# Eight-core graph attention: the second chunk of x is issued after the weights' arrival, and TensorE runs 18 instead of 8 filler products

### What is the reference?

```python
def reference(x, adj, W, a):              # x 4096x128 f32, adj 4096x4096 int32 (1 in 256 set)
    ht = (x @ W).reshape(4096, 4, 32).transpose(1, 0, 2)
    src = einsum('hnd,hd->hn', ht, a[:, :32, 0])
    tgt = einsum('hnd,hd->hn', ht, a[:, 32:, 0])
    e = src[:, :, None] + tgt[:, None, :]
    e = where(e >= 0, e, 0.01 * e)
    e = where(adj[None] > 0, e, -9e15)
    h_prime = einsum('hnm,hmd->hnd', softmax(e, -1), ht)
    return layernorm(x + h_prime.transpose(1, 0, 2).reshape(4096, 128))
```

### What does the change do?

SyncE waits for the weights' semaphore between its issues of x's first and second chunk, so chunks 2 to 5 and the load of the core's own rows are issued behind it. Independently of that, TensorE runs 18 products of ones, not 8, between the product of a and the first score product. No other instruction changes.

```diff
-    WARM, WARM_BEHIND, HOLE, IDLE = 21, 8, 6, 6
+    WARM, WARM_BEHIND, HOLE, IDLE = 21, 18, 6, 6
...
             sp.dma_start(wts[:, :], weights).then_inc(w_in, 16)
             for i in range(XCH):
+                if i == 1:
+                    sp.wait_ge(w_in, 16)
                 sp.dma_start(xT[:, X_CUTS[i]:X_CUTS[i + 1]],
                              x_t[F * X_CUTS[i]:F * X_CUTS[i + 1]].rearrange("(p c) -> p c", p=F)).then_inc(x_in[i], 16)
```

### Where does the old version spend its time?

How to read it: one execution, slowest core, us unless ns; L and a number is a source line. 1 busy time by engine, 2 the same in 40 slices (tenths; PEclk the granted TensorE clock), 3 DMA queues, 4 the chain that set the end, 5 groups by cost and what they waited for, 6 DMA issues and landing times.

```text
span 93.3 us, 2777 instructions; the slowest of 8 cores (92.6 to 93.3 us)
## 1 busy us (share of the span) xinstructions
PE 83.2 (89%) x1144; PEld 78.8 (84%) x1144; DVE 79.8 (86%) x177; ACT 76.2 (82%) x138; POOL 18.2 (20%) x34
## 2 busy tenths in 40 slices
PE   5989999699999999999999999999999999997000
PEld 5849999258989999999999999999999999997000
DVE  0322699989999999999999999999999999776990
ACT  5052699989999999999999999999999999970020
POOL 5999994000000000003210003300000300000000
PEclk9999999999999999999999999999999999999955
DMA  1899999999999999970984003890000460000003
GB/s 50 196 242 302 269 77 75 75 70 78 77 70 71 76 71 73 76 47 1 103 88 41 7 0 36 93 102 1 0 7 0 50 73 0 0 7 0 0 1 112
DMA packets 3180, 6.33 MB, mean 68 GB/s; under 512 B 352, under 2 KB 736, under 8 KB 3168
## 3 DMA queue, kind: packets, MB, share of 16 engines
q0 software_dynamic: 1872, 3.41, 47.5%
q1 hardware_dynamic: 1152, 2.62, 10.3%
q10 hardware_dynamic: 144, 0.13, 0.4%
HBM read 10.88 MB, written 0.26 MB: 119 GB/s over the span
## 4 chain that ended last, share of the span: by engine, by line
PE 69%; DVE 17%; DMA 4%; issue 4%; ACT 1%; DVEq 0%; SPq 0%
PE acc L745 63%; DVE below_slots L435 5%; DMA below_slots<-x_t 4%; PE acc L721 3%; PE acc L697 2%; DVE own_parts L486 2%; DVE kmat L422 2%; DVE own_parts L481 1%; DVE y L671 1%; DVE stats L654 1%; DVE heads L635 1%; DVE edges L403 1%; DVE y L647 1%; DVE joined L536 1%; ACT features L342 1%
## 5 line engine op out<-in xcount | busy, mean ns | idle before, releaser
L318 ACT ACTIVATE below_slots<-srows,features 128x512 int8<-128x512 f32 x96 | 56.8, 1028 | 0.0
L745 PE MATMUL acc<-own_parts,kmat 128*128 128x198 bf16 (+1 forms) x592 | 48.0, 234 | 0.2
L745 PEld LDWEIGHTS acc<-own_parts,kmat 128*128 128x128 fp8e4 x592 | 43.6, 96 | 0.5 <-DVE kmat L422 0.5
L486 DVE TENSOR_TENSOR own_parts<-own_parts 128x528 f32<-128x528 f32 (+2 forms) x32 | 22.5, 703 | 0.4
L422 DVE SCALAR_TENSOR_TENSOR kmat<-edges,below_slots 128x512 uint32<-128x512 uint32 x32 | 21.7, 682 | 0.9 <-ACT below_slots L318 0.9
L745 PE MATMUL acc<-own_parts,edges 128*128 128x99 bf16 x368 | 20.6, 207 | 0.2 <-DVE own_parts L486 0.2
L745 PEld LDWEIGHTS acc<-own_parts,edges 128*128 128x128 fp8e4 x368 | 18.6, 96 | 0.4 <-DVE own_parts L486 0.4
L291 POOL DMA_DIRECT2D kmat<-edges x5 | 4.3, 862 | 53.8 <-PE acc L745 53.8
L481 DVE TENSOR_TENSOR own_parts<-features,et 128x528 f32<-128x528 f32 (+2 forms) x16 | 11.2, 701 | 0.2 <-ACT et L353 0.2
L721 PEld LDWEIGHTS acc<-wx,below_slots 128*128 128x128 f32 x64 | 9.3, 226 | 1.2 <-issue 1.0
L721 PE MATMUL acc<-wx,below_slots 128*128 128x132 f32 (+1 forms) x64 | 9.3, 314 | 0.0
(11 more groups left out here) (66 smaller groups left out, 40.4 us busy)
## 6 DMA issues: line engine op xcount, KB each, us to landing
edges<-adj_t POOLq DMA_DIRECT2D x8, 256.0 KB, 21.1
below_slots<-x_t SPq DMA_DIRECT2D x3, 512.0 KB, 7.9
kmat<-edges POOLq DMA_DIRECT2D x5, 256.0 KB, 4.9
below_slots<-x_t SPq DMA_DIRECT2D x2, 256.0 KB, 4.1
y<-x_own SPq DMA_DIRECT2D x1, 256.0 KB, 14.5
wts<-weights SPq DMA_DIRECT2D x1, 129.0 KB, 2.5
out<-y ACTq DMA_DIRECT2D x1, 128.0 KB, 2.0
out<-y SPq DMA_DIRECT2D x1, 128.0 KB, 2.0
```

The costliest lines, as they stand in the source:

```text
L318: nc.scalar.activation(below[g % CSLOTS][:, i * ROWS:(i + 1) * ROWS].bitcast(i8), srow[h] if h else s_negative[:, :], ACT.Sign, bias=t[:, ...
L486: ins = nc.vector.tensor_tensor(sides[:, :, :, part, :], sides[:, :, :, part - 1, :], upper[:, :, :, part - 1, :, 1], ALU.subtract)
L745: return nc.tensor.matmul(sums(h, j)[:, of], masks[:, cols].bitcast(fp8), parts16[h % VSLOTS][:, b * GT + i, 1::2][:, of], start=b == 0 an ...
```

### How long did it take before?

| | value |
|---|---|
| time, median of 3 runs | 94.79 us (94.69 to 101.74) |
| time of the profiled execution | 94.98 us |
| its span on the slowest core (core 1) | 93.3 us |
| spans of cores 0 to 7 | 93.0, 93.3, 92.6, 92.9, 92.8, 92.9, 92.8, 92.7 us |
| PE busy | 83.2 us (89%) |
| DVE busy | 79.8 us (86%) |
| ACT busy | 76.2 us (82%) |
| POOL busy | 18.2 us (20%) |

### What was predicted before the run?

Two feeds race into the long product stage, and the third adjacency chunk's conversion sets the end: 24.4 + 0.5 = 24.9 us, plus 68.3 gives a 93.2 us span, plus 1.5 gives 94.7 us, between 94.1 and 95.5.

### What happened to the run time?

Slower: a run takes 7.8% more time than it did.

The changed kernel took 102.52 us (median of 4, 102.40 to 102.62) against 94.81 us (median of 4, 94.69 to 101.74): ratio 1.078, 95% interval 1.071 to 1.085. It is slower by 7.7 us.

What follows compares the result with a forecast made beforehand.

Steps and rivals of the forecast that it cites:

- the sum's last term: From the third adjacency chunk's conversion to the end of the span: 68.3 us, added to 24.9 us.
- The strongest way to the slower side: On one core the clock rises no sooner, the 1.0 us goes through whole, and the time is 95.8 us.
- the slower side: The outcome that the changed kernel is slower by over 2%, chance 0.03.
- The ten added products: Before the first score product: 0.126 us each, 1.26 us in all, so it starts 1.0 us later than 5.37 us.
- their modelled end: End of the products of ones ahead of the score product, forecast near 6.4 us rather than 5.12.
- The earlier clock: Fast clock on most cores by the score product: about 1.0 not 2.04 us, VectorE starting 1 to 2 us earlier.
- The limit by the third adjacency chunk: Its conversion sets the end; the x queue loses some 0.5 us, moving it from 24.4 to 24.9 us.
- the forecast of no difference: Whole kernel: 94.7 us, no difference of note; chance 0.96 of staying within 2%.
- at most 0.6 us to give: Most that an earlier start of VectorE's comparisons is worth until the adjacency data come sooner.

### Why was the prediction wrong?

**The main cause.** With the change, the granted TensorE clock fell to about 0.82 on four to eight cores in every execution, nine of nine in two sets of runs. The kernel before had that in seven of thirteen executions in one of these sets, and in the other one of its four runs had the time of it. The long stage of products then took 65.5 instead of 58.4 us on the slowest core, 7.1 of the 7.3 us by which its span grew. With the projections fed an identity tile in place of x, and the rest of the changed kernel kept, none of ten executions had the drop and the kernel took 96.4 us, against 102.9 us for the change on the same chip. So the drop needs the projections of real data. The change brings them to 2.4 GHz on all eight cores between 5.95 and 7.5 us, where most cores reached that after 8 us before, and with a later rise (the change with 10 in place of 21 products of ones at the beginning, run on another chip) there was no drop in any of four. What it is about the early start that makes the drop the rule is not shown: in an undisturbed execution of the kernel before, all eight cores ran projections of x at 2.4 GHz from 11 to 12 us (10 to 12 matmuls each) at a granted clock of 1.00.

The Trainium skill ("TensorE: Matmul & The Clock Gate", Part 1, the caution on the peak-current limiter) says that the limiter takes a die to 13/16 of the clock, 1.95 GHz, once three of its cores run dense matmuls, that it depends on the data, and that it holds while the load lasts. This case agrees on the size (0.81 in every stretch after the drop), on the data (identity: none of ten) and on the holding (0.81 to the end of the products). It differs on the extent. The page says the whole die, and here the clock dropped by pairs: in one execution cores 0, 1, 6 and 7 were at 0.82 and cores 2 to 5 at 0.97 to 0.99, so that both dies had two cores with the drop and two without. The measurement decides.

**The step that failed** was the sum's last term: 68.3 us from the third adjacency conversion to the end, taken from two cores at a granted clock of 1.00 and treated as fixed. It was 100.6 - 25.3 = 75.3 us on the slowest core. The term holds only while the clock does: on cores without the drop it was 93.6 - 25.48 = 68.1 and 92.7 - 24.55 = 68.2 us. The risk was in view. One of three timed runs of the kernel before was 101.74 us, and the change acts on just what TensorE does in its first microseconds. The strongest way to the slower side should have been that run becoming the rule, at 101.7 us, not one core's late start at 95.8; the slower side was given a chance of 0.03.

**The ten added products** were forecast to move the score product 1.0 us back. On core 1 it moved 0.31 us (5.37 to 5.68). The weights arrived at 3.02 instead of 3.44 us and let the products of ones start 0.41 us sooner, ten more of them cost 1.07 us (2.08 against 1.01) and not 1.26, and the score product started 0.10 us before their modelled end. The shift was 0.18 us on core 2 and 0.93 on core 7, so the term was too large by a factor of three on core 1 and about right on one core.

**The earlier clock** was right in direction and too broad. VectorE's run of comparisons began 1.1 us sooner on core 1 (9.64 against 10.75 us), within the 1 to 2 us forecast. The score product was to take about 1.0 us on most cores, and it did so on three of eight (1.08 to 1.10); four had 1.61 to 1.94 us and one 2.00. That an earlier clock could do harm was not weighed.

**The limit by the third adjacency chunk** held. It was forecast to be converted at 24.9 us on the slowest core; on the four cores without the drop it was converted at 24.55 to 25.48 us, after a wait of 0.72 to 1.89 us for the transfer on each. Their spans were 92.7 to 93.6 us against a forecast of 93.2, up to 0.4 us over it. Without the drop, the forecast of no difference came out in one comparison: a ratio of 1.003 (0.999 to 1.008) with the identity tile. On another chip it did not: with the wait, the 18 products and a shorter start, and no drop, the kernel was 2.0% slower than before (1.2 to 2.9), with core 1 waiting 1.82 us for that chunk until 27.37 us.

**Which half of the change did it.** This is not settled. With the wait between the issues of x's first two chunks as the only change, the kernel had the drop in three of five executions and with the 18 products as the only change in four of five, against two of seven for the kernel before on that chip. The whole change with 10 in place of 21 products of ones at the start had it in none of four. These counts are too small to say that either half by itself makes the drop likelier. What also stays open is whether it matters that the eight cores run fast at the same moment or that the fast projections fall into the time of the x transfers (258 to 321 GB/s on average on core 0 in the changed kernel's two profiled executions from 10 to 12 us); no run separates the two.

### What carries over to other kernels?

On a chip with all cores busy, the granted clock is part of the result: look at it per core before and after, and count the executions with a drop, because a change that only makes a known disturbance likelier reads as a slowdown of its full size, 7.8% here. Warming TensorE earlier was not free in this kernel, where dense float32 products of real data follow; it gained 1.1 us at the head of a chain with at most 0.6 us to give and lost 7.1 us in the long stage. Other data types were not tried. A single high run among the times of a kernel is a price list for the slower side of a forecast.

### What did the runs show of the hardware that was not expected?

- The drop comes in pairs of cores (0 and 1, 2 and 3, 4 and 5, 6 and 7) in every execution that has it and whose clocks are on record; one to four pairs took part.
- It comes in a few microseconds and stays for some eighty: 2.4 GHz products of x began at 7.28 us on core 0, the clock left 1.00 between 11.4 and 11.6 us, and it was at 0.81 to the end of the products, through a stage that runs for 58 us at 1.00 in undisturbed executions.
- The clock also fell in another way, to the lower of the two levels. With the identity tile, core 5 waited 2.24 us for x until 10.65 us, with 0.41 us of matmuls from 8 to 10 us, and its granted clock then was 0.50, which is 1.2 GHz, from 12 to 15 us (7 matmuls in a microsecond instead of 11). Core 0 of the same execution, with 0.54 us of matmuls from 8 to 10 us, stayed at 1.00. Core 5:

```profile
11.00:12.00 1.00, 1.00 (x11) 0.97 0.98 262
12.00:13.00 1.00, 1.00 (x7) 0.50 0.99 182
...
14.00:15.00 1.00, 1.00 (x6) 0.50 0.97 78
15.00:16.00 1.00, 1.00 (x9) 0.82 1.13 104
```
